# Attention contexts gathered in two bursts of four key pairs, five pairs of weights, and adjacency loads from another queue

### What does this kernel compute?

```python
logits = jnp.einsum('thd,shd->hts', q, k)
logits = jnp.where(edge_mask[None] != 0, logits, NEG)
probs = jax.nn.softmax(logits, axis=-1)
ctx = jnp.einsum('hts,shd->thd', probs, v).reshape(T, D)
```

### Which lines change?

A burst covers four key pairs (32 matmuls) and not two, so a unit has two bursts: after step 4, and after step 0 of the next unit. `context_added` counts each pair. The weights get a fifth pair of buffers, which lies where the second adjacency buffer was and, for the last block, in the mask's memory. Adjacency loads for blocks 1 to 3 are issued by POOL, each when the mask before it is made, into one buffer; those of block 0 stay as they were.

```diff
+        adjB_later = sem("adjB_later")
+        fifth_pair = at("fifth_pair", [P, 2, TB], F32, M_ADJB + 4 * KB)
+        fifth_late = at("fifth_late", [P, 2, TB], F32, M_MASKB + 9 * KB)
+        RING = 5
+
+        def weight_pair(n, j):
+
+            slot = (8 * n + j) % RING
+            if slot < 4:
+                return weights[:, slot, :, :]
+            return (fifth_late if n >= N - H else fifth_pair)[:, :, :]
...
-                    if n and n + 1 + H < N:
-                        sp.wait_ge(maskB_next, n + H)
-                        load_adjB(*divmod(n + 1 + H, H))
...
-                    if n == 0:
-                        for h_ in range(2):
-                            sp.wait_ge(maskB_next, H - 1 + h_)
-                            load_adjB(1, h_)
...
+                def next_adjB(b, h):
+                    pool.wait_ge(maskB_next, H * b + h)
+                    pool.dma_start(adjB[:, 0, :, :], adjT_t[:, 2 * h:2 * h + 2, b * TB:(b + 1) * TB])\
+                        .then_inc(adjB_later, 16)
...
+                next_adjB(1, 0)
...
                         mask_b(b + 1, h)
+                        if n + 1 + H < N:
+                            next_adjB(*divmod(n + 1 + H, H))
...
-                    dve.wait_ge(context_added, 4 * n + 6)
+                    dve.wait_ge(context_added, 8 * (n + 1))
...
-                        act.wait_ge(context_added, 4 * n + j // 2 + 1)
-                        act.activation(weights[:, j % 4, :, :], ps[:, 2 + 2 * (j % 2):4 + 2 * (j % 2), :],
+                        if n == 0 and j == RING - 1:
+                            act.wait_ge(maskB_next, H)
+                        at_least(act, context_added, 8 * n + j + 1 - RING)
+                        act.activation(weight_pair(n, j), ps[:, 2 + 2 * (j % 2):4 + 2 * (j % 2), :],
                                        ACT.Exp).then_inc(weights_ready, 1)
...
-                    pe.wait_ge(weights_ready, 8 * n + 2 * g + 3)
-                    for j in (2 * g, 2 * g + 1):
+                    pe.wait_ge(weights_ready, 8 * n + 4 * g + 5)
+                    for j in range(4 * g, 4 * g + 4):
...
-                    mm.then_inc(context_added, 1)
+                        mm.then_inc(context_added, 1)
...
                         if j == 0 and n:
-                            add_context(n - 1, (n - 1) % H, 3)
-                        elif j and j % 2 == 0:
-                            add_context(n, h, j // 2 - 1)
+                            add_context(n - 1, (n - 1) % H, 1)
+                        elif j == 4:
+                            add_context(n, h, 0)
```

More of the change, by code:

```diff
@@ L474, in load_adjB @@
                 def load_adjB(b, h):
-                    sp.dma_start(adjB[:, h % 2, :, :], adjT_t[:, 2 * h:2 * h + 2, bass.ds(b * TB, TB)])\
+                    sp.dma_start(adjB[:, h % 2, :, :], adjT_t[:, 2 * h:2 * h + 2, b * TB:(b + 1) * TB])\
                         .then_inc(adjB_in[h % 2], 16)
@@ L671, in _ @@
                 load_expert_set(sp, 0)
-                sp.wait_ge(context_added, 4 * N + 2)
+                sp.wait_ge(context_added, 8 * N)
                 for e in range(3, E):
@@ L725, in _ @@
                     sp.wait_ge(adjA_in[i], 16 * NB * TPB // 2)
-                    sp.wait_ge(adjB_in[i], 16 * N // 2)
+                    sp.wait_ge(adjB_in[i], 16 * H // 2)
+                sp.wait_ge(adjB_later, 16 * (N - H))
                 for q in range(2):
@@ L791, in mask_b @@
                             pool.wait_ge(k_out[i], K_OUT[i])
-                    pool.wait_ge(adjB_in[h % 2], 16 * (b * (H // 2) + h // 2 + 1))
-                    pool.tensor_scalar(maskB[:, b % 2, 2 * h:2 * h + 2, :], adjB[:, h % 2, :, :], 0.0, NO_EDGE,
+                    if b:
+                        pool.wait_ge(adjB_later, 16 * (H * (b - 1) + h + 1))
+                    else:
+                        pool.wait_ge(adjB_in[h % 2], 16 * (h // 2 + 1))
+                    pool.tensor_scalar(maskB[:, b % 2, 2 * h:2 * h + 2, :], adjB[:, h % 2 if b == 0 else 0, :, :], 0.0, NO_EDGE,
                                        ALU.is_equal, ALU.mult).then_inc(maskB_next, 1)
+                def next_adjB(b, h):
+                    pool.wait_ge(maskB_next, H * b + h)
+                    pool.dma_start(adjB[:, 0, :, :], adjT_t[:, 2 * h:2 * h + 2, b * TB:(b + 1) * TB])\
+                        .then_inc(adjB_later, 16)
                 def scale_context(n, h):
@@ L961, in _ @@
                 for i in range(2):
-                    dve.memset(credit[:, 1 + i:2 + i], 0.0).then_inc(context_added, 1)
                     dve.memset(credit[:, 3 + i:4 + i], 0.0).then_inc(context_out[i], 16)
@@ L1817, in add_context @@
                                                v_all[:, 2 * j + i, h * HD:(h + 1) * HD],
-                                               weights[:, j % 4, i, t * (TB // 2):(t + 1) * (TB // 2)],
+                                               weight_pair(n, j)[:, i, t * (TB // 2):(t + 1) * (TB // 2)],
                                                start=(j == 0), stop=(j == 7), tile_position=(0, at))
-                    mm.then_inc(context_added, 1)
+                        mm.then_inc(context_added, 1)
                 def attention_out(b):
@@ L2021, in _ @@
                 turn_h2(0)
-                add_context(N - 1, H - 1, 3)
+                add_context(N - 1, H - 1, 1)
                 pe.wait_ge(ffn_in, 32)
```

### Where does the old version spend its time?

One profiled execution on the slowest core, in us unless ns is written; L12 is line 12 of the kernel. 1 busy time (PEld: TensorE's weight loads), 2 busy tenths in 40 slices (PEclk: granted clock), 3 DMA queues, 4 the chain that ended last, 5 costly groups with the idle time before them and its releaser, 6 DMA issues. The chain is left out here.

```text
span 1016.3 us, 20737 instructions
## 1 busy us (share of the span) xinstructions
PE 938.0 (92%) x6686; PEld 570.2 (56%) x6750; DVE 676.1 (67%) x2002; ACT 726.3 (71%) x913; POOL 548.1 (54%) x481
## 2 busy tenths in 40 slices
PE   2797999999999999999999999989967999999995
PEld 1364444444444444444444446556655889889874
DVE  7676777888787978778877874655662734434331
ACT  4544999999999899998999995755424554554552
POOL 6647388676676767675665896400553422322321
PEclk9798999999999999999999999999986999999998
DMA  9587765753538563567267546591535232232310
GB/s 295 166 253 202 214 221 194 271 191 122 195 111 280 178 206 118 176 219 251 99 200 258 181 148 231 195 417 46 184 105 191 63 58 43 52 54 38 45 28 3
DMA packets 74122, 165.16 MB, mean 163 GB/s; under 512 B 14402, under 2 KB 42306, under 8 KB 68098
## 3 DMA queue, kind: packets, MB, share of 16 engines
q1 hardware_dynamic: 50306, 95.89, 29.0%
q0 software_dynamic: 19856, 66.75, 21.1%
q10 hardware_dynamic: 3856, 1.19, 0.5%
HBM read 118.48 MB, written 59.60 MB: 175 GB/s over the span
## 5 line engine op out<-in xcount | busy, mean ns | idle before, releaser
L1062 DVE CUSTOM_DVE_ANT_0 masked<-ps,maskA 128x512 f32<-128x512 f32 x512 | 346.1, 688 | 96.9 <-PE ps L1779 94.6
L1578 ACT ACTIVATE masked<-masked,negmax 128x2048 f32<-128x2048 f32 x128 | 256.6, 2005 | 33.5 <-DVE negmax L1068 30.7
L1779 PE MATMUL ps<-ks,qs 96*128 96x512 f32 x512 | 256.1, 534 | 14.0 <-DVE piecemax L1062 13.9
L1681 ACT ACTIVATE weights<-ps 128x1024 f32<-128x1024 f32 x256 | 248.6, 1010 | 20.0 <-PE ps L1804 19.5
L1802 PE MATMUL ps<-qs,ks 98*128 98x512 f32 x512 | 226.0, 501 | 0.8 <-DMA qs<-shift_lo 0.8
L1804 PE MATMUL ps<-maskB,identb 128*128 128x512 bf16 x448 | 176.1, 393 | 0.0
L1779 PEld LDWEIGHTS ps<-ks,qs 96*128 96x128 f32 x512 | 98.9, 193 | 97.0 <-DVE piecemax L1062 80.8
L948 POOL DMA_INDIRECT out_rows<-y,ids x39 | 60.3, 1545 | 153.3 <-DVE y L1293 129.6
L793 POOL TENSOR_SCALAR maskB<-adjB 128x1024 bf16<-128x1024 int32 x32 | 116.5, 3642 | 38.7 <-DMA adjB<-in_adjT 35.3
L1816 PE MATMUL ps<-weights,v_all 128*32 128x256 f32 x2048 | 137.0, 385 | 0.0
L1804 PEld LDWEIGHTS ps<-maskB,identb 128*128 128x128 bf16 x512 | 50.0, 98 | 127.6 <-issue 124.9
(11 more groups left out here) (230 smaller groups left out, 1154.5 us busy)
## 6 DMA issues: line engine op xcount, KB each, us to landing
expert_rows<-pad_rows POOLq DMA_DIRECT2D x73, 272.0 KB, 5.8
split_weights<-whl POOLq DMA_DIRECT2D x36, 512.0 KB, 3.4
adjA<-in_adj SPq DMA_DIRECT2D x16, 1024.0 KB, 7.7
adjB<-in_adjT SPq DMA_DIRECT2D x32, 512.0 KB, 5.7
wall<-split_weights SPq DMA_DIRECT2D x16, 1024.0 KB, 16.1
wch<-in_w1T POOLq DMA_DIRECT2D x14, 512.0 KB, 5.9
wch<-in_w2T POOLq DMA_DIRECT2D x14, 512.0 KB, 5.9
xr<-expert_rows SPq DMA_DIRECT2D x16, 272.0 KB, 2.7
```

Of the source, the lines that this page charges most:

```text
L1062: dve.tensor_tensor_reduce(masked[:, a % 2, k * 512:(k + 1) * 512], ps[:, u % 2, :], maskA[:, a, k * 512:(k + 1) * 512], 1.0, NO_EDGE, ALU ...
L1578: act.activation(masked[:, a % 2, :], masked[:, a % 2, :], ACT.Exp, bias=negmax[:, h % 2, a:a + 1], accum_out=rowsum[:, h % 4, a:a + 1]).t ...
L1681: act.activation(weights[:, j % 4, :, :], ps[:, 2 + 2 * (j % 2):4 + 2 * (j % 2), :], ACT.Exp).then_inc(weights_ready, 1)
L1779: pe.matmul(ps[:, u % 2, :], qs[0:KR, h % 4, a * P:(a + 1) * P], ks[0:KR, h, k * 512:(k + 1) * 512], start=True, stop=True)\
```

### How long did it take before?

| | |
|---|---|
| time, median of 3 runs | 1020.83 us (1019.8 to 1021.85) |
| the profiled execution: time, span | 1018.01 us, 1016.3 us |
| granted clock of TensorE, mean | 0.975 |
| PE busy | 938.0 us, 92% of the span |
| ACT busy | 726.3 us, 71% |
| DVE busy | 676.1 us, 67% |
| POOL busy | 548.1 us, 54% |
| in the stretch 400 to 500 us: PE, ACT, DVE, POOL busy | 98.17, 93.16, 81.72, 67.18 us |
| weights by ACT (L1681), 256 of 128 x 1024 | 104.5 to 642.2 us in the span, 1010 ns each |
| masks by POOL (L793), 32 of 128 x 1024 | 3642 ns each |
| adjacency loads into adjB, 32 | median 5.7 us from issue to landing |

### What was predicted before the run?

The prediction took a ring of waits through PE, DVE and ACT to bound the attention, not PE's work. Its sum was 1020.8 us plus about 44 (50 to 52 half units at 0.86), 1065 us, range 1042 to 1079.

### Did it help?

Change in run time: +4.5%.

| | before | after |
|---|---|---|
| time, median of 4 runs | 1020.85 us (1019.8 to 1021.85) | 1065.84 us (1064.99 to 1069.84) |
| ratio, 95% interval | | 1.0449 (1.042 to 1.0477) |
| the profiled execution: time, span | 1018.01 us, 1016.3 us | 1069.84 us, 1068.1 us |
| granted clock of TensorE, mean | 0.975 | 0.973 |
| first and last weights by ACT start at | 104.5, 642.2 us | 105.1, 691.7 us |

The kernel is slower by 45.0 us. The two profiled executions are further apart, 51.8 us: the one after is the slowest of its four runs, and the one before is faster than all four of the table. Of the 51.8 us the attention, from its first weights to its last, has 48.9 (691.7 - 642.2 less 105.1 - 104.5). So the change acts nearly only there. The code moved by some lines: pieces are L1796 now, maxima L1077 and L1083, row sums L1593, weights L1698, key scores L1819 and L1821, contexts L1833.

A forecast was written before the change was run, and what follows sets the result against it.

The forecast's parts named there:

- That PE looks like the bound and is not: In the attention PE is busy 98.17 us of 100, but a ring through three engines sets its pace.
- The ring and its growth: In the attention, the ring of 8.19 us per half unit grows by 0.86 us, to about 9.05.
- How many half units grow: Of 60 half units in the attention, 50 to 52 grow by 0.86 us, about 44 us.
- That the loads and the single buffer stay off the path: Adjacency loads have twice 8.2 us for a 5.7 landing and 3.6 mask; one buffer suffices, POOL off the path.
- What the saved time on PE turns into: Some 0.15 us saved on PE at each burst left out lies where PE would then wait for ACT.
- That the fifth pair of weights does nothing for the ring: The fifth pair lets ACT run ahead of a burst, but does nothing for the two score-bank pairs holding PE back.
- The way to a faster kernel: PE's rate paces the attention; 0.3 us back per burst left out, 60 half units, 1003 us; faster: chance 0.09.

### Why was the prediction right?

The forecast was 1065 us, from 1042 to 1079, and the changed kernel took 1065.84, slower by 45.0 us.

**Main cause.** In the attention the pace is set by a ring of waits over three engines. After a burst of context matmuls PE makes the last two pieces of a row group, DVE takes the maximum, ACT makes row sums and then odd weights, PE makes key scores in the banks that those weights set free, and the next burst but one (before) or the next (after) closes the ring. It took 8.19 us for half a unit, with one burst of 1.01 us in it; a second burst of the same half unit ran beside ACT's row sums, in a second ring a quarter of a unit later, and made the first no longer. The change merges the two and puts both into one ring: it takes 9.03 us, with a burst of 1.86. That this ring sets the time, and not PE's work, was shown by leaving out half of the context matmuls. With two bursts in a unit, each of 16 matmuls and as long as before, the kernel took 1020.66 us beside 1020.68 of the kernel before; the same matmuls in four bursts of 8 took 1003.61. With all else of the change kept and four bursts of 16 again, the time was that of before, 1020.27 us, so the bursts carry the loss.

**That PE looks like the bound and is not: right.** PE was busy 98 us of 100, yet the time did not change when it lost half of its context matmuls. The page "Perfetto Trace Analysis" of the Trainium skill, section "Identifying the Most-Contended Engine", says that the busy share of matmuls is no good measure of how close TensorE is to its roofline, because they are pipelined, and names the busy share of weight loads as one of two better ones. The trace agrees: before, matmuls were in work 196.35 us of 200 and weight loads 91.66, and PE did have time to spare.

**The ring and its growth: right.** 0.86 us in half a unit was forecast, from an estimated burst of 1.87 us. The burst measured 1.86 to 1.87, and the ring's other links moved by 0.02 at most.

**How many half units grow: right in sum, in part by luck.** The 0.86 us were counted on 50 to 52 of 60 half units, 44 us, and on nothing else. Between the two profiled executions 44 half units grew by 0.6 to 1.1 us, which is 36.7 us; the others gave 10.8, of which the first two alone 3.8. So the count was too high by six to eight, and growth that was not in the sum made up for it. The total of 47.4 is that of two executions 51.8 us apart, where the medians differ by 45.0.

**That the loads and the single buffer stay off the path: right.** With four short bursts and all else of the change kept, the kernel took 1020.27 us beside 1020.68 before.

**What the saved time on PE turns into: partly wrong.** The forecast said that PE would wait for ACT there. Its key scores did, 12.4 us where it had been 0.8. But most of PE's new idle time stands before its pieces, which wait for DVE to read a bank: 44.0 us where it had been 14.0. DVE in turn gets nothing new to read during a long burst: its idle time before the maxima of pieces rose from 96.9 to 143.2 us. The term stood outside the sum, so the time was not touched by it.

**That the fifth pair of weights does nothing for the ring: right, and short.** It was not said what the pair prevents. With four pairs and the same two bursts the kernel took 1119.75 us, as ACT's weights then wait 2.5 us for the burst to read what they overwrite. The fifth pair saves 54 us of a loss that only the long bursts bring.

**The way to a faster kernel**, that PE's rate sets the pace and each change-over left out gives back 0.3 us, was excluded by the two kernels with half of the contexts. A burst of 8, 16 and 32 matmuls takes 0.57, 1.00 and 1.87 us to the next piece, so each 8 matmuls are 0.43 and one burst left out gives 0.14 and not 0.3. PE does save these 0.28 us in a unit, and waits for longer.

**Left open.** With the two long bursts one step later, so that they stand after a row group's last piece, the kernel took 1051.68 us where a model of the waits had 1038. ACT then waited for weight buffers, 47.9 us before the weights of the four old pairs; that more buffers would bring the time down further was not tried.

### What carries over to other kernels?

Where several engines are nearly full at once (here PE, ACT and DVE were busy 98, 93 and 82 us of 100), a busy share does not name the bound. Follow one period of the timeline through what released what, until it comes back to its start. The time is the sum of that ring, and work outside it costs nothing as long as it makes no other ring longer and fills no engine. Merging two pieces of work to save a change-over pays only if the merged piece is outside the ring, or if the half that was outside is shorter than the change-over saved: here 1.00 us of burst went into the ring to save 0.14. More buffers help only the ring that passes through them, so ask first which buffer's release stands in it: the score banks here, and the weights only once bursts were long.

### What did the runs show of the hardware?

Bursts of 8, 16 and 32 context matmuls (128 x 32 column tiles, float32, 256 columns) take 0.57, 1.00 and 1.87 us to the next piece. They lie on one line within the trace's rounding: 0.054 us for each matmul and a fixed 0.14 us for a burst. That is smaller than the pause of the weight loads would suggest: before the burst they stood idle for 0.34 us in the median of the kernel before.

Longer batches of one kind brought no clock. The page "Perfetto Trace Analysis" of the Trainium skill, section "Matmul Optimizations", says that the matmul engine scales its power with utilization and that matmuls should therefore run back to back in batches. In this kernel the granted clock was already 1.00 of full (2.4 GHz) from 300 to 500 us with bursts of 16, and it was 1.00 with bursts of 32, so that advice had nothing to give here.
